# Layer 1's experts: the last 64 gate columns and the last 64 up columns on two halves of TensorE's columns

### What does this kernel compute?

```python
# L1_ffn: DIM = 256, HID = 704, N_ROUTED = 7, TOPK = 2, 4 x 512 tokens
def _expert(x, wg, wu, wd):
    return jax.nn.silu(x @ wg) * (x @ wu) @ wd
shared_out = _expert(x, shared_gate, shared_up, shared_down)
...
for e in range(n_exp):
    combined = combined + _expert(xf, routed_gate[e], routed_up[e], routed_down[e]) * weights[:, e:e + 1]
return shared_out + combined.reshape(b, s, d)
```

### Which lines change?

The last block's gate matmuls write partitions 0 to 63 and its up matmuls partitions 64 to 127 of one PSUM bank, in the order gate, up, gate, up. ScalarE then writes the Silu into partitions 64 to 127 of its buffer, and VectorE multiplies there and writes partitions 0 to 63 of the hidden block. The number of instructions of each kind stays. Besides, TensorE's loop over the shared expert's chunks is written out for layer 1 too, where it was a hardware loop.

```diff
+        def last_halves(pe, bank, s, src, n):
+
+            g, u, _ = wviews(1, s)
+            for kc in range(DC):
+                for wv, rows in ((g, slice(0, F1_LAST)), (u, slice(P - F1_LAST, P))):
+                    mm = pe.matmul(psum[rows, bank, 0:n], wv[:, kc, (F1 - 1) * P:(F1 - 1) * P + F1_LAST], src(kc),
+                                   start=(kc == 0), stop=(kc == DC - 1))
+            return mm
...
@@ ffn_pe
                         if w < P:
                             pe.sem_inc(waited_pe, 1)
+                        if w < P:
+                            last_halves(pe, n % 2, wsl(layer, e), lambda kc: HT[:, kc, at], CH).then_inc(f.up, 1)
+                            continue
                         for wv, bank in ((g, 0), (u, 2)):
...
-                if layer == 2 and e == 0:
+                if e == 0:
                     for i in range(NCH // 2):
                         for c in range(2):
-                            chunk(i, c, (i, c) == (0, 0))
+                            chunk(i, c, layer == 2 and (i, c) == (0, 0))
...
@@ ffn_act
-                                act.activation(sg[0:w, n % 2, :], psum[0:w, n % 2, :], ACT.Silu).then_inc(f.act, 1)
+                                act.activation(sg[P - w:P, n % 2, :], psum[0:w, n % 2, :], ACT.Silu).then_inc(f.act, 1)
...
@@ moe_pe
                     pe.wait_ge(moe.hid, i * (2 * nf) + (hb + n + 1))
+                    if w < P:
+                        last_halves(pe, n % 2, s, lambda kc: XT[:, s, kc, :], GT).then_inc(moe.up, 1)
+                        continue
                     for wv, bank in ((g, 0), (u, 2)):
...
@@ moe_act
-                        act.activation(sg[0:w, n % 2, 0:GT], psum[0:w, n % 2, 0:GT],
+                        act.activation(sg[P - w:P, n % 2, 0:GT], psum[0:w, n % 2, 0:GT],
                                        ACT.Silu if layer == 1 else ACT.Gelu).then_inc(moe.act, 1)
...
@@ moe_dve (ffn_dve in the same way)
-                        dve.tensor_tensor(hidT[0:w, k, :], sg[0:w, n % 2, 0:GT], psum[0:w, 2 + n % 2, 0:GT],
-                                          ALU.mult).then_inc(moe.hid, 1)
+                        dve.tensor_tensor(hidT[0:w, k, :], sg[P - w:P, n % 2, 0:GT],
+                                          psum[P - w:P, (2 if w == P else 0) + n % 2, 0:GT], ALU.mult
+                                          ).then_inc(moe.hid, 1)
```

More of the change, by code:

```diff
@@ L1563, in ffn_dve @@
                                 dve.wait_ge(f.act, i * (2 * nf) + (n + 1))
-                                dve.tensor_tensor(hid[0:w, c, k, :], sg[0:w, n % 2, :], psum[0:w, 2 + n % 2, :],
-                                                  ALU.mult).then_inc(f.hid, 1)
+                                dve.tensor_tensor(hid[0:w, c, k, :], sg[P - w:P, n % 2, :],
+                                                  psum[P - w:P, (2 if w == P else 0) + n % 2, :], ALU.mult
+                                                  ).then_inc(f.hid, 1)
                         for tt in range(TPC):
```

### What did one profiled run look like?

One profiled execution on the slowest core, in us unless ns is written; L12 is line 12 of the kernel. 1 busy time (PEld: TensorE's weight loads), 2 busy tenths in 40 slices (PEclk: granted clock), 3 DMA queues, 4 the chain that ended last, 5 costly groups with the idle time before them and its releaser, 6 DMA issues.

```text
span 2824.0 us, 39891 instructions
## 1 busy us (share of the span) xinstructions
PE 2366.6 (84%) x12748; PEld 1730.8 (61%) x12748; DVE 1095.2 (39%) x3421; ACT 954.1 (34%) x2221; POOL 647.5 (23%) x855
## 2 busy tenths in 40 slices
PE   3887587899999976998998799999996599629992
PEld 2564355557777754666665566688883266528882
DVE  5886467211111134455455521010005577502222
ACT  2774366111111113454544321222222277302220
POOL 2761484400000021000000040000005176040104
PEclk7998798899999988999999699999998799659996
DMA  7680674113444432000000210045542466035553
GB/s 140 113 175 17 101 122 78 55 44 114 157 166 166 171 108 69 1 1 2 0 0 1 79 67 32 0 153 195 195 156 67 61 109 99 0 125 192 199 187 123
DMA packets 134382, 271.30 MB, mean 96 GB/s; under 512 B 14096, under 2 KB 118588, under 8 KB 125696
## 3 DMA queue, kind: packets, MB, share of 16 engines
q1 hardware_dynamic: 115840, 117.65, 19.5%
q0 software_dynamic: 18432, 152.33, 14.5%
HBM read 214.04 MB, written 56.36 MB: 96 GB/s over the span
## 4 chain that ended last, share of the span: by engine, by line
PE 68%; POOL 7%; DVE 7%; DMA 7%; issue 6%; ACT 4%; SPq 0%; DVEq 0%; POOLq 0%; ACTq 0%
PE psum L1685 19%; PE psum L1696 12%; PE psum L1500 7%; PE psum L1514 6%; PE psum L1001 3%; PE psum L1046 2%; DMA parts<-HT 2%; PE psum L1113 2%; PE psum L1061 2%; DMA arena<-yrows,Srow 2%; PE psum L558 2%; POOL arena L1658 2%; PE psum L847 2%; PE psum L618 2%; PE psum L994 2%
## 5 line engine op out<-in xcount | busy, mean ns | idle before, releaser
L1685 PE MATMUL psum<-arena 128*128 128x256 f32 (+1 forms) x2400 | 540.6, 384 | 6.1 <-DMA arena<-in_f3r,Srow 4.3
L1685 PEld LDWEIGHTS psum<-arena 128*128 128x128 f32 (+1 forms) x2400 | 441.3, 188 | 96.2 <-issue 22.0
L1696 PE MATMUL psum<-arena 128*128 128x256 f32 x1504 | 348.2, 384 | 0.0
L1696 PEld LDWEIGHTS psum<-arena 128*128 128x128 f32 x1504 | 275.3, 190 | 54.5 <-issue 22.3
L518 DVE CUSTOM_DVE_ANT_0 Srow<-psum,biasL 128x256 f32<-128x256 f32 (+1 forms) x768 | 266.1, 397 | 108.2 <-PE psum L501 101.5
L1751 DVE TENSOR_TENSOR arena<-arena,psum 128x256 f32<-128x256 f32 x224 | 94.2, 421 | 504.2 <-ACT arena L1729 504.2
L571 ACT ACTIVATE PTb<-psum 128x512 f32<-128x512 f32 (+1 forms) x384 | 210.2, 558 | 118.6 <-PE psum L558 116.5
L558 PE MATMUL psum<-ident,Srow 128*128 128x128 f32 x1408 | 225.4, 280 | 25.2 <-POOL Srow L532 11.3
L1641 POOL COPY Srow<-Srow 128x1 uint32 (+1 forms) x64 | 11.9, 186 | 958.7 <-ACT arena L1710 503.2
L501 PE MATMUL psum<-arena 96*128 96x256 bf16 (+1 forms) x768 | 148.5, 277 | 96.1 <-DMA arena<-parts 66.6
L1729 ACT ACTIVATE arena<-psum 128x256 f32<-128x256 f32 x224 | 85.9, 383 | 365.9 <-PE psum L1685 365.8
(11 more groups left out here) (258 smaller groups left out, 3159.3 us busy)
## 6 DMA issues: line engine op xcount, KB each, us to landing
arena<-parts SPq DMA_DIRECT2D x288, 128.0 KB, 6.1
arena<-xrows SPq DMA_DIRECT2D x64, 256.0 KB, 2.8
yrows<-arena SPq DMA_DIRECT2D x64, 256.0 KB, 2.1
parts<-HT SPq DMA_DIRECT2D x32, 384.0 KB, 3.2
parts<-arena SPq DMA_DIRECT2D x16, 384.0 KB, 3.2
xrows<-arena SPq DMA_DIRECT2D x1, 5888.0 KB, 22.7
arena<-in_f2s SPq DMA_DIRECT2D x2, 2180.0 KB, 10.9
arena<-in_w SPq DMA_DIRECT2D x6, 512.0 KB, 3.7
```

Source lines behind the costliest of these rows:

```text
L1685: mm = pe.matmul(psum[0:w, bank + n % 2, 0:GT], wv[:, kc, k * P:k * P + w], XT[:, s, kc, :], start=(kc == 0), stop=(kc == DC - 1))
L1696: mm = pe.matmul(psum[:, 4 + s, t * D:(t + 1) * D], hidT[0:w, k, t * P:(t + 1) * P], d[0:w, k, :], start=(k == 0), stop=(k == nf - 1))
```

### What were the times without the change?

| what | value |
|---|---|
| time, median of 3 | 2822.82 us (2822.25 to 2825.64) |
| the profiled execution's own time | 2825.72 us |
| its span in the profile | 2824.0 us |
| mean granted TensorE clock | 0.919 |
| TensorE busy (matmuls) | 2366.6 us, 84% of the span |
| VectorE busy | 1095.2 us, 39% |
| ScalarE busy | 954.1 us, 34% |
| GpSimd busy | 647.5 us, 23% |
| chain that ended last, by engine | PE 68%, POOL 7%, DVE 7%, DMA 7%, issue 6%, ACT 4% |
| chain, L1685 / L1696 (routed experts of layers 1 to 3) | 19% / 12% |
| chain, L1500 / L1514 (shared experts of layers 1 and 2) | 7% / 6% |

### What was predicted before the run?

The prediction took TensorE to bound the changed stretch; 16.5 us from 22 routed tiles and 5.5 to 7 us from the shared expert, together about 22.5 us, gave 2801 us, with a range of 2795 to 2811 us.

### Faster or slower?

The kernel now needs 0.72% less time.

| | before | after |
|---|---|---|
| time, median | 2822.25 us (2818.07 to 2825.64, 5 runs) | 2797.88 us (2796.09 to 2806.57, 5 runs) |
| ratio, 95% interval | | 0.9928 [0.9908, 0.9947] |
| the profiled execution's own time | 2825.72 us | 2796.09 us |
| its span | 2824.0 us | 2794.3 us |
| mean granted TensorE clock | 0.919 | 0.921 |

The kernel became 24.4 us faster by the medians. The two profiled spans are 29.7 us apart, more than the medians, so the stretches have to be looked at one by one. Executions of one kernel differ: the five of the change lie at 2796 to 2798 us (clock 0.920 and 0.921) and at 2806 us (0.917 and 0.918), and 17 further ones of the kernel before run from 2814.54 to 2832.05 us. A few microseconds between two single profiles are therefore no finding, unless a stretch that repeats shows them.

A forecast was written before the change was run, and what follows sets the result against it.

The forecast's parts named there:

- TensorE bounds the stretch: Shared expert and routed tiles: TensorE busy 363.00 of 363.00 us between 655 and 1018 us, so a shorter stream shortens the span.
- opposite halves overlap: Line 1061, same 128*64 form alternating in one bank: 16 records take 1.88 us, 0.117 us each.
- The price of a routed tile: Eight 64-column records per tile: 1.79 us becomes about 0.94 plus some 0.1 us; 0.75 us saved, times 22 tiles 16.5 us.
- The shared expert, 5.5 to 7 us saved: Shared expert: 32 records of 512 columns take 14.6 us, of which 5.5 to 7 us go.
- five slots for eight, up to half: Shared expert: eight records of 512 columns shrink to five slots, at best to half, giving 5.5 to 7 us.
- Both terms: The two savings summed: 16.5 us in 22 routed tiles and 5.5 to 7 us in the shared expert, about 22.5 us.
- overlap as neighbours in an alternating order: Blocks of 64 columns: gate and up matmuls alternate on opposite column halves, so that neighbours may overlap.
- nothing else becomes the limit behind the shorter block: Routed tile: VectorE's last product ends at 700.94 us, the down matmul loads weights at 702.76 us; both move with the block.
- the written-out loop is neutral: TensorE's unrolled loop should neither gain nor cost, as TensorE has no gaps there.
- The stated risk: Denser stream lowers the granted clock: 0.95 over these 500 us adds 25 us, takes all the gain, ends at about 2826 us.

### Why the prediction held, and where its sum was off

The main cause of the 24.4 us is that the gate's and the up's 64-column matmuls, put on opposite halves of the array's columns, run at the same time, in a stretch where TensorE has no idle time. The block of 64 takes 1.01 us instead of 1.87 us in each of 22 routed tiles and 1.87 us instead of 3.58 us in each of four shared chunks: 22 x 0.86 + 4 x 1.71 = 25.8 us. From the shared expert's first matmul to the last routed one the profile went from 1030.14 - 519.09 = 511.1 us to 1003.60 - 519.10 = 484.5 us. With the up matmuls back on the first half, in a bank of their own, and the order and the written-out loop kept, the tile took 17.05 us again and the kernel 2826.15 us, 1.0007 [0.999, 1.0024] of before. With the halves kept and only the shared bank given up, the block still took 1.01 us.

- That TensorE bounds the stretch, so that what leaves its stream leaves the span: right. It is still busy for 329.38 of 329.40 us in the last twenty tiles, and the stage after began earlier by what was saved.
- That opposite halves overlap, taken from layer 2's attention, whose 128*64 matmuls added 0.117 us a record: right, and the price carried over. Here a record adds 1.01 / 8 = 0.126 us. The Trainium skill says in "TensorE: Matmul & The Clock Gate", Part 3, "Packing small matmuls — row/col tiling", that small matmuls at different tile positions of the array run concurrently, and that where the output starts in PSUM picks the column position. The trace agrees, with 1.87 / 1.01 = 1.85 times for two.
- The price of a routed tile, 0.75 us saved and 16.5 us in all: too low. The sum took the old block at 8 x 0.224 = 1.79 us, the price of full records, and added 0.1 us for the block's ends to the new form alone. The old block took 1.87 us, so it has these ends too: 40 full records take 8.83 us, 0.221 us each, and 1.87 - 8 x 0.221 = 0.10 us. The new block was put at 1.04 us and took 1.01 us. Saved are 0.86 us a tile, 18.9 us in all.
- The shared expert, 5.5 to 7 us saved if eight records take five slots of one record's time, or at best four ("five slots for eight, up to half"): 4 x 1.71 = 6.8 us lie in that range, but only because it reached so far; five slots, for which the prediction gave no working, are not what happens. A full record of 512 columns adds 17.36 / 40 = 0.434 us, so 1.87 us are 4.3 slots: the records go in pairs from the first on. Both terms were low, 22.5 us together against 25.8 us by the blocks. That the medians moved by 24.4 us, nearer to the sum than the blocks are, is luck: a difference of 1.4 us lies within the spread of the executions.
- That matmuls on opposite halves overlap as neighbours in an alternating order, as the prediction's words suggest: the overlap is right, the need to alternate wrong, without harm to the number. With both gates ahead of both ups the block took 1.02 us and the kernel 2801.68 us.
- That nothing else becomes the limit behind the shorter block: right. VectorE's last product still ends 1.80 us before TensorE needs it, against 1.82 us. That the written-out loop is neutral: right, as with the loop kept and the halves undone the time was that of before (1.0007).
- The stated risk, a lower granted clock for the denser stream: it did not come. The clock is 1.00 in the twenty tiles before and after.

Two remainders of the single profiles are not explained by the change. The last 1020 us are 3.2 us shorter at a clock of 0.90 instead of 0.89, in code that did not change. The first routed tile's first 48 records took 12.45 us before, where later ones took 10.70 us, and afterwards 8.89 + 1.01 us. The kernel with the halves undone has no slow first tile either (8.90 + 1.87 us), but its first shared chunk is slower by 34.99 - 33.59 = 1.4 us than before; the mean granted clock over the first chunk is 0.97 before, 0.95 after the change and 0.94 with the halves undone, and over the first two tiles 0.95, 1.00 and 1.00. So these parts go with the time at which the clock is granted in full, and not with the halves. What sets that time stays open.

### What carries over to other kernels?

When TensorE is the only thing without idle time, look for matmuls with 64 or fewer output columns: before, such a record cost 1.87 / 8 = 0.234 us against 0.221 us for twice the columns. Two that are independent shared the time of one here, once their outputs went to different halves of the PSUM partitions; look for a line of the same kernel that does so already, and take the price from it. The price of the old form must come from that form's own stretch of the trace: the full records beside it gave 1.79 us for the block and the busy time of its own group 8 x 0.243 = 1.94 us, while the chain of waits shows 1.87 us.

### What did the runs show of the hardware that was not expected?

Matmuls on the two halves need not alternate in the program: gate, gate, up, up took 1.02 us and gate, up, gate, up 1.01 us. The bank does not matter either: the block took 1.01 us with one and with two.

Weight loads pair up as well. The loads of the 22 blocks of 64, first with both kinds on one half, in the order of the change, and then with the change itself:

```profile
L1468 PEld LDWEIGHTS psum<-arena 128*64 128x64 f32 x176 | 22.3, 136 | 17.7 <-issue 7.3
```

```profile
L1468 PEld LDWEIGHTS psum<-arena 128*64 128x64 f32 x176 | 10.7, 136 | 10.5 <-issue 7.3
```

The 176 loads of 136 ns add up to 23.9 us. On one half they keep the loader busy for 22.3 us, so nearly one after another; on two halves for 10.7 us, so two at a time. The Trainium skill ("TensorE: Matmul & The Clock Gate", Part 3, "The mechanism") has weight loads overlap with matmuls under way only where the row group differs. Here all these loads use the same 128 rows; loads of the two halves overlap with each other, and loads overlap with matmuls in the kernel before already (280.13 us of loads in 363.00 us without a gap between matmuls), so the measurement decides.

A block of 64 keeps a small fixed cost in either form: 1.87 - 8 x 0.221 = 0.10 us on one half, 1.01 - 4 x 0.221 = 0.13 us on two (0.221 = 8.83 / 40, what a full record adds). What it is made of was not tried.

Moving data across the partitions costs next to nothing here: ScalarE's Silu from partitions 0 to 63 into 64 to 127 takes 0.38 us and VectorE's product back to 0 to 63 takes 0.42 us, against 0.38 and 0.41 us in place.
